# Attention on one core: projections of the next batch as one block, a third bank for maxima, and a new order of loads and mixes

## The diff under test

- The projections of batch 1 move to the start, behind the turned tokens of batch 1; those of batches 2 and 3 move to the ends of batches 0 and 1, behind the output projection. No odd round holds projections any more. They use banks 4 and 7 (batch 1) and 0 to 3 (batches 2 and 3).
- Every round but the first uses three banks for maxima.
- Only the mixed tokens of batch 1 are loaded at the start; those of batches 2 and 3, the output weights and the output bias are loaded behind the first batch's stores and first reads. The bias of the values has a semaphore of its own.
- VectorE mixes batch 1 ahead of the low parts of the first projections, and normalises it between them. It mixes batches 2 and 3 together behind the first maxima.
- The stores and reads of the next operands move with the projections; ScalarE and SyncE get waits for the stores of the batch before and for the first placed maxima.

```diff
         small_loaded = sem("small_loaded")
+        bv_loaded = sem("bv_loaded")
         aug_loaded = [[sem(f"aug_loaded{v}{u}") for u in range(2)] for v in range(2)]
...
-        def is_first(b):
-            return isinstance(b, int) and b == 0
-        def banks_m(u, q):
-            early = tuple(range(BANK_LATE)) if isinstance(q, int) and q == 0 else ()
-            return (BANK_M, BANK_M + 1, *early) if early or u == 1 else (BANK_M, BANK_M + 1, BANK_CTX)
+        def banks_m(q):
+            return (BANK_M, BANK_M + 1, 0, 1, 2, 3) if q == 0 else (BANK_M, BANK_M + 1, BANK_CTX)
...
-            return psum[:, BANK_M + n % 2 if b == 0 else BANK_CTX, :]
+            return psum[:, {0: (BANK_M, BANK_M + 1) * 2, 1: (BANK_LATE, BANK_CTX) * 2}.get(b, range(4))[n], :]
...
         PIECES = (((3, 0),), ((2, 0),), ((0, 0), (1, 256)))
-        SMALL = 3 * 16
+        SMALL = 2 * 16
         ALL = range(len(PIECES))
...
             def _(sp):
-                for c in range(1, NCH):
+                def load_mixed(c):
                     sp.dma_start(landing_of(c), mixed[c * 2 * S:(c + 1) * 2 * S, :]
                                  .rearrange("(i p w) d -> p i (w d)", p=P, w=2)).then_inc(landed[c - 1], 16)
-                sp.dma_start(bv[:, :], bv_in.partition_broadcast(P)).then_inc(small_loaded, 16)
-                sp.dma_start(wout[:, :, :], wout_in.rearrange("(k p) n -> p k n", p=P)).then_inc(small_loaded, 16)
-                sp.dma_start(bo[:, :], bo_in.partition_broadcast(P)).then_inc(small_loaded, 16)
+                load_mixed(1)
+                sp.dma_start(bv[:, :], bv_in.partition_broadcast(P)).then_inc(bv_loaded, 16)
...
                             store(b, p)
+                        if b == 1:
+                            sp.wait_ge(peak_placed, PLACED)
                         sp.wait_ge(split_stored, (b * 4 + 2 * t + 2) * STORED)
...
                 store_and_extend(0)
+                for c in range(2, NCH):
+                    load_mixed(c)
+                sp.dma_start(wout[:, :, :], wout_in.rearrange("(k p) n -> p k n", p=P)).then_inc(small_loaded, 16)
+                sp.dma_start(bo[:, :], bo_in.partition_broadcast(P)).then_inc(small_loaded, 16)
                 extend_second(0)
+                store_and_extend(1)
...
                     if ahead:
-                        store_and_extend(b + 1)
                         sp.wait_ge(peak_placed, (b * 2 + 2) * PLACED)
                         extend_second(b + 1)
+                    if ahead == 2:
+                        store_and_extend(b + 2)
...
                 def extend_queries(b):
+                    if b == 1:
+                        pool.wait_ge(peak_placed, PLACED)
                     if b >= 2:
...
+                extend_queries(1)
                 add_bias(0)
...
                         add_bias(b + 1)
-                        extend_queries(b + 1)
                         pool.wait_ge(peak_placed, (b * 2 + 2) * PLACED)
                         extend_second_queries(b + 1)
+                    if ahead == 2:
+                        extend_queries(b + 2)
...
                     t = ORDER[p]
+                    if b >= 1 and p == 0:
+                        act.wait_ge(split_stored, b * 4 * STORED)
                     act.wait_ge(qk_done, b * 4 + p + 1)
...
                     split_tokens(1, k)
+                for p in range(4):
+                    split_projection(1, p)
                 negate(1)
...
                         exps(b, s)
-                        if ahead and 1 <= s <= 4:
-                            split_projection(b + 1, s - 1)
                     negate(b * 2 + 2)
...
                             split_tokens(b + 2, k)
+                        for p in range(4):
+                            split_projection(b + 2, p)
...
                         pe.wait_ge(xlo_done, b * KD + KD)
-                    elif b >= 1:
-                        pe.wait_ge(qklo_done, b * 4 + p)
-                    elif p >= 2:
-                        pe.wait_ge(qklo_done, p - 1)
+                    elif b < 2 and p >= 2:
+                        pe.wait_ge(qklo_done, b * 4 + p - 1)
                     t = ORDER[p]
...
-                    ring = banks_m(u, q)
+                    ring = banks_m(q)
                     if m >= len(ring):
...
                     turn_tokens(1, k)
+                for p in range(4):
+                    project(1, p)
                 for w in range(2):
...
                     if b == 0:
-                        pe.wait_ge(xlo_done, 2 * KD)
+                        pe.wait_ge(qklo_done, 2 * 4)
+                    elif ahead:
+                        pe.wait_ge(qklo_done, (b + 1) * 4 + 2)
                     pe.wait_ge(peak_placed, (b * 2 + 1) * PLACED)
...
                     if b >= 1 and ahead:
-                        pe.wait_ge(xlo_done, (b + 2) * KD)
+                        pe.wait_ge(qklo_done, (b + 2) * 4)
                     for w in range(2):
...
                             max_scores(1, b * 2 + 1, k, 2)
-                        if ahead and k < 4:
-                            project(b + 1, k)
                     turn_peak(b * 2 + 1)
-                    if ahead:
-                        pe.wait_ge(qklo_done, (b + 1) * 4 + 4)
                     contexts(b, 0)
...
                         project_out(b, i)
+                    if ahead == 2:
+                        for p in range(4):
+                            project(b + 2, p)
                     if ahead:
...
                         piece, m = PIECES[n], len(PIECES) * k + n
-                        ring = banks_m(u, q)
+                        ring = banks_m(q)
                         dve.wait_ge(piece_done, q * UP + m + 1)
...
                         m = 2 * len(PIECES) * (k // 2) + 2 * n + t
-                        ring = banks_m(0, 0)
+                        ring = banks_m(0)
                         dve.wait_ge(piece_done, m - t + 2)
...
                     split_tokens(0, k)
-                for p in range(4):
+                mix(1)
+                for p in range(2):
                     split_projection(0, p)
-                dve.wait_ge(small_loaded, SMALL)
+                dve.wait_ge(tokens_done, 1)
+                normalise_start(dve, nc, x, TT, TT, 0, stats, moments, rstd, 0, stats_done, moments_done, rstd_done)
+                split_projection(0, 2)
+                normalise_finish(dve, nc, 0, rstd, rstd_done)
+                split_projection(0, 3)
+                normalise_apply(nc, x, TT, TT, moments, rstd, 0, xt, 0, xt_done)
+                dve.wait_ge(bv_loaded, 16)
                 dve.wait_ge(vx_ones, 1)
...
                     values(0, i)
-                mix(1)
-                dve.wait_ge(tokens_done, 1)
-                normalise(1, 0)
                 for k in range(KD):
                     split_tokens(1, k)
+                for p in range(4):
+                    split_projection(1, p)
                 dve.wait_ge(peak_zero, 1)
...
                 mix(2)
+                mix(3)
+                dve.wait_ge(tokens_done, 3)
...
                     for k in range(U2):
-                        maxima(1, b * 2 + 1, k, ALL[:1])
-                        if ahead and 1 <= k <= 4:
-                            split_projection(b + 1, k - 1)
-                        maxima(1, b * 2 + 1, k, ALL[1:])
-                        if b == 0 and k == 1:
-                            mix(3)
-                            dve.wait_ge(tokens_done, 3)
+                        maxima(1, b * 2 + 1, k, ALL)
                     if ahead == 2:
...
                             split_tokens(b + 2, k)
+                        for p in range(4):
+                            split_projection(b + 2, p)
```

## The computation

```python
x = x + 0.5 * _L0_ffn_ref(_layernorm(x), ...)
x = x + _L0_attn_ref(_layernorm(x), Wqkv, b_qkv, Wout, b_out)
x = x + 0.5 * _L0_ffn_ref(_layernorm(x), ...)

def _L0_attn_ref(x, Wqkv, b_qkv, Wout, b_out):
    qkv = x @ Wqkv.T + b_qkv
    q, k, v = jnp.split(qkv, 3, axis=-1)      # each B, S, H, hd
    scores = jnp.einsum('bqhd,bkhd->bhqk', q, k) * scale
    scores = scores + bias[None, :, None, :]
    scores = jnp.where(causal[None, None, :, :], scores, -1000000000.0)
    p = jax.nn.softmax(scores, axis=-1)
    ctx = jnp.einsum('bhqk,bkhd->bqhd', p, v).reshape(B, S, D)
    return ctx @ Wout.T + b_out
```

## Where the time went without the edit

| what | value |
|---|---|
| median time | 757.35 us |
| profiled execution: own time, span | 750.14 us, 748.3 us |
| TensorE busy over the span | 587.9 us (79%) |
| VectorE busy over the span | 406.1 us (54%) |
| ScalarE busy over the span | 294.2 us (39%) |
| attention, from its first token transpose to the last turn of maxima | 220.31 to 495.1 us |
| odd round of batch 0, first scores to turn of maxima | 277.23 to 309.24 = 32.0 us |
| odd round of batch 1 | 347.72 to 373.09 = 25.4 us |
| odd round of batch 2 | 412.25 to 439.13 = 26.9 us |
| odd round of batch 3 (no projections in it) | 476.68 to 495.1 = 18.4 us |
| even rounds of batches 0, 1, 2, first scores to the contexts behind them | 316.42 to 330.82, 380.95 to 395.35, 446.23 to 460.62 = 14.4 us each |
| TensorE's granted clock, 220 to 260, 260 to 274, 274 to 320, 320 to 345 us | 0.67, 0.50, 0.80, 1.00 of 2.4 GHz |

### Its profile

How to read it: one execution, slowest core, us unless ns; L and a number is a source line. 1 busy time by engine, 2 the same in 40 slices (tenths; PEclk the granted TensorE clock), 3 DMA queues, 4 the chain that set the end, 5 groups by cost and what they waited for, 6 DMA issues and landing times. The chain is left out here.

```text
span 748.3 us, 13170 instructions
## 1 busy us (share of the span) xinstructions
PE 587.9 (79%) x4618; PEld 466.0 (62%) x4618; DVE 406.1 (54%) x1016; ACT 294.2 (39%) x688; POOL 297.5 (40%) x295
## 2 busy tenths in 40 slices
PE   3899859999715278898899889877589986999950
PEld 3788758889614145467556545744468875999950
DVE  5727914554355286665774546640682782444426
ACT  3353315555301014364552545444235331555530
POOL 6363587777426540100010000000146458777740
PEclk9789969999958557999999999998789996999985
DMA  8421123353238824640570364000043102333328
GB/s 245 142 87 49 32 85 106 106 179 106 72 107 273 189 40 120 161 62 25 198 119 2 108 173 64 1 2 2 28 152 90 48 11 71 105 103 103 108 95 306
DMA packets 49710, 76.17 MB, mean 102 GB/s; under 512 B 7312, under 2 KB 29520, under 8 KB 49616
## 3 DMA queue, kind: packets, MB, share of 16 engines
q1 hardware_dynamic: 38448, 47.93, 21.2%
q0 software_dynamic: 10688, 27.28, 14.4%
q10 hardware_dynamic: 512, 0.13, 0.1%
HBM read 46.28 MB, written 29.10 MB: 101 GB/s over the span
## 5 line engine op out<-in xcount | busy, mean ns | idle before, releaser
L1702 DVE TENSOR_REDUCE peak<-psum 128x1 f32<-128x512 f32 x224 | 95.7, 484 | 50.3 <-PE psum L1428 49.2
L1415 PE MATMUL psum<-kx,qx 63*128 63x256 f32 (+2 forms) x256 | 87.6, 425 | 26.2 <-DVE peak L1702 13.3
L1184 POOL DMA_DIRECT2D qx<-extended_qk x16 | 9.5, 594 | 178.6 <-DMA extended_qk<-qklo 155.6
L1428 PE MATMUL psum<-mask_b,ident_b 64*128 64x128 bf16 x1024 | 74.9, 231 | 0.0
L1415 PEld LDWEIGHTS psum<-kx,qx 63*128 63x128 f32 x256 | 42.6, 202 | 45.8 <-DVE peak L1702 22.2
L1328 ACT ACTIVATE probs<-psum 128x896 f32<-128x896 f32 x64 | 58.8, 919 | 29.6 <-PE psum L1428 29.6
L1463 PE MATMUL psum<-qx,kx 64*128 64x512 f32 (+1 forms) x128 | 54.9, 463 | 12.5 <-DMA qx<-neg_peak 4.4
L120 PE MATMUL psum<-a_eguhi,a_xnlo 128*128 x156 | 49.1, 357 | 3.1 <-issue 1.8
L120 PE MATMUL psum<-b_eguhi,b_xnlo 128*128 x156 | 49.1, 357 | 3.0 <-issue 1.5
L1428 PEld LDWEIGHTS psum<-mask_b,ident_b 64*128 64x128 bf16 x1024 | 38.2, 100 | 20.0 <-issue 9.5
L1550 PE MATMUL psum<-probs,vx 128*32 128x128 f32 (+3 forms) x512 | 42.7, 485 | 1.6 <-DVE peak L1702 1.0
(11 more groups left out here) (350 smaller groups left out, 1863.9 us busy)
## 6 DMA issues: line engine op xcount, KB each, us to landing
extended_qk<-qkhi SPq DMA_DIRECT2D x32, 256.0 KB, 4.6
kx<-extended_qk SPq DMA_DIRECT2D x16, 384.0 KB, 4.7
qx<-extended_qk POOLq DMA_DIRECT2D x16, 384.0 KB, 9.2
extended_qk<-qklo SPq DMA_DIRECT2D x16, 256.0 KB, 5.7
probs<-mixed SPq DMA_DIRECT2D x3, 1024.0 KB, 8.3
raw<-in_wg SPq DMA_DIRECT2D x16, 176.0 KB, 2.4
raw<-in_wu SPq DMA_DIRECT2D x16, 176.0 KB, 2.6
raw<-in_wd SPq DMA_DIRECT2D x16, 176.0 KB
```

The lines of the kernel that those rows point to most:

```text
L1184: eng.dma_start(dst.bitcast(F32), extended_qk[b % 2, n, feats].rearrange("(h d) g c -> (d g) h c", d=HD))\
L1415: pe.matmul(psum[:, bank, col:col + keys], qx[q // 2 % 2][u][rows, j, i * P:(i + 1) * P], kx[q // 2 % 2][u][rows, j, 0:keys], start=col == ...
L1428: last[t] = pe.matmul(out, ident_b[half_of(t), h, :], mask_b[half_of(t), h, which, :], start=False, stop=h == 1, skip_group_check=True)
L1702: last = nc.vector.reduce_max(peak[:, at:at + 1], psum[:, ring[m % len(ring)], col:col + (i + 1) * P], AX_X)
```

## On the chip

The kernel now needs 3.6% less time.

The changed kernel took 727.01 us (median of 4 runs, 724.76 to 728.30), the kernel before beside it 756.08 us; the ratio is 0.964, 95% interval 0.9604 to 0.9675. In a second session it took 726.63 us beside 752.92 us (ratio 0.9667, 0.9597 to 0.9737).

The account below looks back on a forecast made before the run. TensorE was taken to set attention's pace, held up in odd rounds by VectorE's two free banks and stretched by projections. Savings of 39.1 - 15.2 + 4 = 28 us off 757.35 gave 729 us, range 720 to 740.

Parts of the forecast that it names:

- the forecast had 39.1: Odd rounds of all four batches: savings of 14.3, 10.1, 11.6 and 3.1 us without projections and with a third bank.
- An odd round should take what an even one does plus 0.9 us, 15.3 us: Odd rounds of batches 1 to 3: the even round's 14.4 us plus about 0.9 for last reductions before the turn.
- Batch 0's odd round should take 17.7 us: Batch 0's odd round: 6.6 us of mixes precede VectorE's maxima, some 3 behind TensorE's start; 17.7 us, saving 14.3.
- The batch ends should cost 13.2 us for the projections and 2 for waits: Ends of batches 0 and 1: four projection groups each, 6.6 us per end, plus 2 us waiting on the splits.
- The 1.66 us: Time forecast for one projection group, making the four at a batch end cost 6.6 us.
- The projections of batch 1 should be free in the wait for the first operands: Start: batch 1's four projections fall into the 11.62 us TensorE waited for first operands, so cost nothing.
- The first operands should land 4 us earlier: Start: 2 MB fewer loads ahead of the first stores bring operands some 4 us earlier; VectorE's order roughly neutral.
- The step that failed: Start: the 4 us from earlier first operands were added in full to the saving, as + 4.

## Looking back

### Why the prediction was right

The forecast was 729 us with 28 us saved; 727.01 us was measured, 29 below the median before (26 in a second session). The main cause of the gain is that the odd rounds lost the projections and gained a third bank for maxima: in the traces the four rounds fell from 102.7 to 62.8 us, 39.9 us, and the forecast had 39.1. When the third bank alone was taken back, the rounds took 15.7 us more again; that compares with the 23.2 us by which attention as a whole got shorter.

- *An odd round should take what an even one does plus 0.9 us, 15.3 us.* Measured 15.17, 15.18 and 14.93 us in batches 1 to 3. That rested on reading the even round, with three banks and no projection, as the pattern. It was right for the right reason: with two banks again and the projections left at their new places, the odd rounds took 3.6 to 4.7 us longer each, 15.7 us together, and the kernel 738.89 us, 12 more.
- *Batch 0's odd round should take 17.7 us, because some 3 us of VectorE's mixes would lie behind TensorE's start.* It took 17.48 us, but the reason was wrong and the number was luck. TensorE's first scores came at 273.48 us, 6.67 us behind the turn of maxima where it had been 3.46; the mixes were done by then, at 273.08 us, and VectorE waited 3.80 us for its first piece. What the round has beyond 15.2 us goes with the granted clock, which was 0.50 for its first 6.8 us, as it had been since the first maxima, and 1.00 in the whole of batch 1's. With the loads in their old order 2.8 us of the mixes did lie behind TensorE's start, and the round took 17.20 us, no longer, again with a mean clock of 0.55 in its first 6.6 us. The clock was not varied by itself.

VectorE's timeline of the changed kernel, then two windows of it (window, us, busy time and count of TensorE, its weight loads, VectorE, ScalarE, GpSimd, then granted clock, DMA share, GB/s):

```profile
266.68 1.66 DVE L128 SCALAR_TENSOR_TENSOR x<-probs,weight,x 128x256 f32<-128x256 f32 x4
...
271.40 1.68 DVE L132 SCALAR_TENSOR_TENSOR x<-probs,weight,x 128x256 f32<-128x256 f32 x4
276.89 1.16 DVE L1715 TENSOR_REDUCE peak<-psum 128x1 f32<-128x512 f32 x2 [3.80 <-PE psum L1438]
```

```profile
273.48:280.30 6.82, 6.82 (x57) 6.20 (x58) 2.93 (x6) 3.33 (x7) 0.63 (x1) 0.50 0.55 131
...
336.24:351.41 15.17, 13.99 (x193) 10.19 (x192) 13.81 (x35) 11.60 (x25) 0.58 (x1) 1.00 0.66 200
```

- *What the bank and the place of the projections are each worth.* For batches 1 and 2, removing the projections alone (two banks kept) saves 25.37 - 18.87 and 26.88 - 19.90 us, 13.5 in all, and running them at the batch ends costs 6.93 + 6.95 = 13.9 us. Moving them there alone is worth nothing; what it buys is their bank. The 8.0 us left in these two batches equal the third bank's 8.4 us less 0.4. With the projections of batches 2 and 3 put back inside, the kernel took 730.04 us, not clear of the changed kernel's 727.01 by the intervals of the two.
- *The batch ends should cost 13.2 us for the projections and 2 for waits.* Measured 13.9 us: behind a wait of 1.71 us for the low parts of the tokens, four groups took 5.79 us, 1.45 us each instead of 1.66. The 1.66 us counted the tail of a group's last matmul; the matmuls behind a single group start 1.59 us after it, and three more groups right behind the first added 1.40 us each.
- *The projections of batch 1 should be free in the wait for the first operands.* They were: behind the last of them TensorE still waited 4.40 us. With two banks kept, batch 0's odd round still fell by 32.01 - 21.12 = 10.9 us, the largest single piece after the banks. The same step gave 6.5 and 7.0 us in batches 1 and 2, so that some 4 us of it have another cause; the new place of the mixes is one candidate, the granted clock of 0.82 in the old round another, and no run set them apart.
- *The first operands should land 4 us earlier, while VectorE's new order delays as much as it helps.* The first half came, 4.7 us less to the first maxima; the second was wrong. With the loads new but VectorE's order old the stretch took 37.5 us, with the loads old and VectorE's order new 38.6, with both new 34.7 (33.9 in a second trace), and 39.4 before. Each order alone yields 2 us or less, both together 4.7: with the loads old the operands come late, with VectorE's order old the projections do. So the 4 us came, but from both orders and not from the loads alone.
- *The step that failed: those 4 us were entered as a net gain.* Loads taken from in front of the first stores don't vanish. The 2 MB went out as two transfers at 244.3 us and landed only 16 and 24 us later; the reads and stores queued behind them were still under way when the first maxima were placed from 267.6 us on, and the two 8 KB transfers of the maxima landed in a median of 4.9 us instead of 1.9. The wait ahead of batch 0's scores grew from 2.99 to 6.19 us. Over the whole start, to batch 0's first scores, the gain is 4.74 + 0.18 - 3.21 = 1.7 us. With the loads in the old order the wait was 2.99 us again, and batch 0's first scores came 0.9 us later than in the changed kernel, counted from the first token transpose; with VectorE's order old they came 2.2 us later.

DMA rows of the kernel before, 262 to 278 us, and of the changed one, 255 to 274 us (destination<-source, queue, count, KB each, median us to landing):

```profile
qx<-neg_peak ACTq DMA_DIRECT2D x2, 8.0 KB, 1.9
```

```profile
extended_qk<-qkhi SPq DMA_DIRECT2D x4, 256.0 KB, 11.8
extended_qk<-qklo SPq DMA_DIRECT2D x2, 256.0 KB, 11.2
kx<-extended_qk SPq DMA_DIRECT2D x1, 384.0 KB, 21.7
...
qx<-neg_peak ACTq DMA_DIRECT2D x2, 8.0 KB, 4.9
```

The maxima go out on ScalarE's queue, the big transfers on SyncE's; a queue of their own did not spare them. The Trainium skill (DMA: Bandwidth & Descriptors, section Issuing engines are not separate DMA queues) says that transfers started by different engines run on the same 16 DMA engines and interleave; the trace agrees, 1.9 us where the DMA engines moved 5 GB/s between the turn of maxima and the scores, and 4.9 us where they moved 271.

- *A cost that the forecast did not have.* In batch 1 the stretch from the turn of maxima to the even round took 9.07 us instead of 7.86, with 2.61 us of wait for the placed maxima instead of 1.40, and behind it the even round took 18.96 us instead of 16.69, at a mean granted clock of 0.82 instead of 1.00. That is 3.5 us lost. What made the maxima late is open. The block of batch 2's projections also sends its stores and reads as one burst, but a second trace of the same kernel has the burst too, and took 7.85 and 16.69 us there; and in the stretch itself the DMA engines moved 90 GB/s, less than the 104 before the change.

Over eight traces, TensorE had been waiting 2.3 to 3.2 us for a DMA ahead of each of the seven even rounds with the lower clock, and 1.4 us or less ahead of the 17 that kept 16.7 us. The Trainium skill (TensorE: Matmul & The Clock Gate, section HAM oscillation — how this bites in real kernels) describes DMA waits between bursts of matmuls after which the next burst starts at the lower clock. The traces agree that the lower clock followed each such wait, but not that the burst starts with it: the first 0.4 to 2.3 us of the seven rounds still ran at 1.00, and then came a spell at 0.50 that made the round 1.3 to 2.4 us longer. In 15 of the other 17 a spell of some 3 us at 0.50 lay in the contexts ahead of the round instead, which kept TensorE busy for 6.3 to 6.5 us instead of 4.8. In six of the seven the contexts had run at 1.00, so there the spell came later and was not one more; only the case above, 18.96 us, had both.

The sum of the pieces: 15.7 us for the third bank, 10.9 us for the rest of batch 0's odd round and 1.7 us of the start, less 0.4 us for moving the projections of batches 2 and 3, 3.5 us for batch 1's wait and longer even round and 1.1 us at the end of attention, make 23.3 us, against 23.2 us between the two traces. By the traces the forecast of 28 us is thus some 5 us too high, by the medians 1 us too low or 2 us too high; that it came so close to the medians is in part luck, as the executions of the kernel before lie 8 us apart. Where the rest of the difference of the medians lies is open, as is the net worth of the load order: with the old one the kernel took 732.09 us in another session, but its traced attention, 293.1 us, was as short as the changed kernel's 293.4.

### What to carry to other kernels

Where a stretch of the same kernel already runs in the form that a change gives to others, take its length as the forecast: here the even round's 14.4 us plus the tail of one reduction foretold the new odd rounds of batches 1 to 3 within 0.4 us. Look then whether the number came by the path that was forecast: batch 0's round was foretold within 0.2 us by a cause that was not there. Ask of a moved block what it occupied besides time; here moving the projections was worth nothing by itself, and the PSUM bank that they gave up was worth 3.6 to 4.7 us a round. A load pushed behind an urgent transfer lands on the next urgent one, however small; look at what is on the DMA engines when each short, critical transfer goes out.

### What the runs showed of the hardware

- A wait of 2.3 to 3.2 us without TensorE work was followed in seven of seven cases by a spell at the lower granted clock that began 0.4 to 2.3 us into the next round and made it 1.3 to 2.4 us longer; after 1.4 us or less it never was, in 17 cases. The granted clock also fell to 0.50 for some 3 us within the contexts ahead of 15 of those 17, with no wait above 0.9 us ahead of the contexts.
- Two 8 KB transfers took 1.9 us where the DMA engines moved 5 GB/s, and 4.9 us where they moved 271 GB/s, on another queue than the traffic. The mean rate alone does not foretell it: behind batch 1's odd round the same two took 7.1 us at 90 GB/s in the changed kernel, and 2.2 us at 111 GB/s with the projections inside the rounds.
- The last stretch of attention, the same work in all kernels, took 41.8 to 47.5 us, with the mean granted clock at 0.89 in the shortest and 0.76 in the longest; what sets that was not tried.
